# Storing the head parts in their six-product order, with one stack fill a head group, a weights' slice every step, and half of the maxima rows issued by ScalarE

## What was changed

The scratch gets the shape (2, 2, 48 rows, columns): for each of query and key the first three, two and one parts, so a part is stored up to three times. A pair is stored by six transfers in place of one (two in pair 0) and filled by two in place of six. Weights' slices are loaded and cut one a step in steps 0 to 5, and two in step 6, none in step 7. Group 1's maxima rows are issued by ScalarE right behind its copy, on its own queue. From step 0 on, the loads of x and the mask go ahead of the even batch's maxima rows.

```diff
-WEIGHTS_AT = {step: (2 * (step - 4), 2 * (step - 4) + 1) for step in range(4, 8)}
+WEIGHTS_AT = {step: (step,) if step < PAIRS - 2 else (step, step + 1) for step in range(PAIRS - 1)}
...
-    scratch = nc.dram_tensor("parts_scratch", (2, 10 * DK, H * 2 * P), BF16, kind="Internal").ap()
+    scratch = nc.dram_tensor("parts_scratch", (2, 2, QROWS, H * 2 * P), BF16, kind="Internal").ap()
...
 def store_parts(k):
...
-    for m, n in ((PARTS, 2 * PARTS), (0, PARTS)) if k == 0 else ((0, 2 * PARTS),):
-        sp.wait_ge(s_parts, k + 2 if n - m > PARTS else 1 if m else 2)
-        sp.dma_start(scratch[k % 2, m * DK:n * DK].rearrange("(n d) (h t) -> (d h) n t", d=DK, h=H),
-                     qk_parts[:, k % 2, m:n]).then_inc(s_scratch[k % 2], 16)
+    for w in (1, 0):
+        sp.wait_ge(s_parts, k + 2 if k else 2 - w)
+        row = 0
+        for n in (3, 2, 1):
+            parts = qk_parts[:, k % 2, 2 * PARTS - n:] if w else qk_parts[:, k % 2, 0:n]
+            sp.dma_start(scratch[k % 2, w, row * DK:(row + n) * DK].rearrange("(n d) (h t) -> (d h) n t",
+                                                                             d=DK, h=H), parts)\
+                .then_inc(s_scratch[k % 2], 16)
+            row += n
...
 def fill_stack(k):
...
-    for n in (3, 2, 1):
-        for g in range(2):
-            fill_rows_of(sp, k, g, n)
+    for g in range(2):
+        heads = slice(g * GROUP * 2 * P, (g + 1) * GROUP * 2 * P)
+        sp.dma_start(stack[64 * g:64 * g + QROWS, k % STACK_RING].rearrange("r w h t -> r w (h t)"),
+                     scratch[k % 2, :, :, heads].rearrange("w r x -> r w x"))\
+            .then_inc(s_stack[k % STACK_RING], 16)
...
 def fill_max_rows(b):
-    for g in range(2):
-        row, part = 64 * g + QROWS, PARTS * GROUP * g
-        sp.dma_start(stack[row:row + PARTS, b // 2 % STACK_RING, 0, :, t],
-                     max_t[part:part + PARTS * GROUP, b % 2, :]).then_inc(s_c_row[b % 2], 16)
+    sp.dma_start(stack[QROWS:TROWS, b // 2 % STACK_RING, 0, :, t],
+                 max_t[0:PARTS * GROUP, b % 2, :]).then_inc(s_c_row[b % 2], 16)
...
+                if j >= 0 and j + 5 < PAIRS:
+                    load_x(j + 5)
+                    load_mask(j + 5)
                 if batch_exists(2 * j + 2):
                     fill_max_rows(2 * j + 2)
-                if 3 <= j + 5 < PAIRS:
+                if j < 0 and 3 <= j + 5:
                     load_x(j + 5)
-                if 2 <= j + 5 < PAIRS:
+                if j < 0 and 2 <= j + 5:
                     load_mask(j + 5)
...
 def copy_max_t(b):                                # ScalarE
...
+    act_e.wait_ge(s_c_t_sb, b + 1)
+    act_e.dma_start(stack[64 + QROWS:64 + TROWS, b // 2 % STACK_RING, 0, :, b % 2 * P:b % 2 * P + P],
+                    max_t[PARTS * GROUP:, b % 2, :]).then_inc(s_c_row[b % 2], 16)
```

More of the change, by code:

```diff
@@ L286, in stored @@
         def stored(k):
-            return 16 * (k // 2 + 1) + (16 if k % 2 == 0 else 0)
+            return 96 * (k // 2 + 1)
         def act_of(n):
@@ L299, in high_half @@
             return x.bitcast(BF16).rearrange("p g (n two) -> p g n two", two=2)[:, :, :, 1]
[L301 to L308, removed]
         block = ctx.enter_context(nc.Block())
@@ L326, in store_parts @@
                 if k >= 2:
-                    sp.wait_ge(s_stack[(k - 2) % STACK_RING], 96 * ((k - 2) // STACK_RING + 1))
-                for m, n in ((PARTS, 2 * PARTS), (0, PARTS)) if k == 0 else ((0, 2 * PARTS),):
-                    sp.wait_ge(s_parts, k + 2 if n - m > PARTS else 1 if m else 2)
-                    sp.dma_start(scratch[k % 2, m * DK:n * DK].rearrange("(n d) (h t) -> (d h) n t", d=DK, h=H),
-                                 qk_parts[:, k % 2, m:n]).then_inc(s_scratch[k % 2], 16)
+                    sp.wait_ge(s_stack[(k - 2) % STACK_RING], 32 * ((k - 2) // STACK_RING + 1))
+                for w in (1, 0):
[7 more added lines that the diff above has]
+                        row += n
             def fill_stack(k):
@@ L1068, in scores @@
                 if b % 2 == 0 and h == 0:
-                    pe.wait_ge(s_stack[k % STACK_RING], 96 * (k // STACK_RING + 1))
+                    pe.wait_ge(s_stack[k % STACK_RING], 32 * (k // STACK_RING + 1))
                 for n in range(G):
```

## The computation

```python
def layer(x, ctx, mask):                         # x, ctx: (16, 128, 128)
    x = x + tanh(g_xattn) * xattn(layernorm(x), ctx, ctx, mask)
    return x + tanh(g_ffn) * moe(layernorm(x))

def xattn(query, key_in, value, mask):           # 16 heads of 8
    q, k, v = (split_heads(a @ w.T + b) for ...)
    scores = einsum('bhqd,bhkd->bhqk', q, k) / sqrt(8)
    attn = softmax(where(mask == 0, -1e9, scores))
    return merge(attn @ v) @ w_out.T + b_out

def moe(x):                                      # 8 experts and a shared one, 176 hidden each
    s = softmax(x @ gate_w.T); idx = top_k(s + gate_b, 2); rw = s at idx, else 0
    h = silu((x @ w1 + b1) * (x @ w3 + b3))      # of every expert
    return sum_e rw[e] * (h @ w2 + b2) + shared_expert(x)
```

## Baseline

| what | value |
|---|---|
| time, median of 3 (lowest to highest) | 282.44 us (282.31 to 282.7) |
| the profiled execution: its own time, its span | 285.32 us, 283.5 us |
| PE busy | 227.8 us (80%) |
| DVE busy | 189.5 us (67%) |
| ACT busy | 167.7 us (59%) |
| POOL busy | 144.7 us (51%) |
| DMA queue q1 (issued by SyncE) | 30.19 MB, 37.3% of 16 engines |
| first and last matmul of the scores, L1072 | 22.4 us, 124.3 us |
| first matmul of the expert stage, L1227 | 139.2 us |
| mean granted TensorE clock | 0.901 |

### Its profile

One profiled execution on the slowest core, in us unless ns is written; L12 is line 12 of the kernel. 1 busy time (PEld: TensorE's weight loads), 2 busy tenths in 40 slices (PEclk: granted clock), 3 DMA queues, 4 the chain that ended last, 5 costly groups with the idle time before them and its releaser, 6 DMA issues. The chain is left out here.

```text
span 283.5 us, 5819 instructions
## 1 busy us (share of the span) xinstructions
PE 227.8 (80%) x2024; PEld 160.3 (57%) x2024; DVE 189.5 (67%) x388; ACT 167.7 (59%) x317; POOL 144.7 (51%) x177
## 2 busy tenths in 40 slices
PE   1627697949896979986578695987999899999973
PEld 0313345636573647564355473855778688878842
DVE  7465548845994975785336464679976977689971
ACT  2211144734674754766627465888669788888860
POOL 5883131413543361816604756455457677777650
PEclk9985559977999996999779999998899999999995
DMA  7345545545536464114602313203354165323401
GB/s 229 100 136 161 134 152 140 173 131 156 166 99 183 137 175 135 50 47 97 106 0 79 108 63 90 75 0 104 87 138 128 40 151 160 100 75 108 119 0 37
DMA packets 28237, 30.96 MB, mean 109 GB/s; under 512 B 4208, under 2 KB 20848, under 8 KB 28208
## 3 DMA queue, kind: packets, MB, share of 16 engines
q1 hardware_dynamic: 27712, 30.19, 37.3%
q10 hardware_dynamic: 496, 0.40, 0.4%
HBM read 25.07 MB, written 4.26 MB: 103 GB/s over the span
## 5 line engine op out<-in xcount | busy, mean ns | idle before, releaser
L533 POOL TENSOR_TENSOR hid_lo<-xin,hid_hi 128x512 fp32r<-128x512 f32 x50 | 72.8, 1460 | 50.2 <-ACT hid_hi L708 50.1
L795 DVE TENSOR_REDUCE neg_max<-score_banks 128x8 f32<-128x1024 f32 x32 | 39.0, 1219 | 18.7 <-PE score_banks L1072 18.7
L974 DVE SCALAR_TENSOR_TENSOR xin<-act,ecols_sb,weight_rows 128x512 f32<-128x512 f32 x44 | 43.8, 996 | 7.6 <-ACT act L703 3.7
L958 DVE SCALAR_TENSOR_TENSOR stack<-score_banks,ecols_sb,stack 128x512 f32<-128x512 f32 (+1 forms) x35 | 26.1, 747 | 22.8 <-ACT stack L696 12.4
L585 ACT ACTIVATE probs<-prob_banks 128x1024 f32<-128x1024 f32 x32 | 32.4, 1013 | 13.9 <-PE prob_banks L1085 13.9
L708 ACT ACTIVATE hid_hi<-xin 128x512 fp32r<-128x512 f32 x52 | 32.5, 624 | 8.0 <-DVE xin L974 8.0
L703 ACT ACTIVATE act<-stack 128x512 f32<-128x512 f32 x48 | 30.0, 626 | 1.8 <-ACT weight_t L627 1.2
L696 ACT ACTIVATE stack<-prob_banks,ecols_sb 128x512 f32<-128x512 f32 x32 | 21.9, 684 | 15.4 <-PE prob_banks L1229 15.4
L1239 PE MATMUL bank<-hid_hi,we_hi 128*128 128x512 f32 x52 | 22.1, 424 | 4.1 <-ACT y_t L713 2.8
L1245 PE MATMUL bank<-hid_lo,we_hi 128*128 128x512 f32 x52 | 21.6, 416 | 1.9 <-POOL hid_lo L533 1.6
L1072 PE MATMUL score_banks<-stack 48*128 48x128 bf16 x256 | 14.6, 243 | 9.4 <-DMA stack<-parts_scratch 9.4
(11 more groups left out here) (143 smaller groups left out, 570.6 us busy)
## 6 DMA issues: line engine op xcount, KB each, us to landing
weight_rows<-routing_scratch SPq DMA_DIRECT2D x16, 256.0 KB, 3.4
stack<-parts_scratch SPq DMA_DIRECT2D x16, 192.0 KB
parts_scratch<-qk_parts SPq DMA_DIRECT2D x7, 384.0 KB, 3.8
we_in<-experts SPq DMA_DIRECT2D x7, 312.0 KB, 3.8
xin<-xc SPq DMA_DIRECT2D x8, 256.0 KB, 3.4
mask_in<-mk SPq DMA_DIRECT2D x8, 256.0 KB, 3.7
stack<-parts_scratch SPq DMA_DIRECT2D x16, 128.0 KB
weight_rows<-routing_scratch SPq DMA_DIRECT2D x8, 224.0 KB, 3.1
```

Source lines behind the costliest of these rows:

```text
L533: pool.tensor_tensor(hid_lo[:, n % HID_RING], hid[:, n % HID_SLOTS], hid_hi[:, n % HID_RING], ALU.subtract).then_inc(s_hid_lo, 1)
L795: dve.tensor_reduce(neg_max[:, b % 2, :, 0, G * h:G * h + G], score_banks[:, :, :].rearrange("p g (h k) -> p g h k", h=G), AX.X, ALU.max, ...
L958: dve.scalar_tensor_tensor(z[0:i, k], z1_bank[k][0:i], ecols_sb[0:i, 0, m:m + 1], z3[0:i, k], ALU.add, ALU.mult).then_inc(s_z, 1)
L974: dve.scalar_tensor_tensor(hid[:, k], act_of(n), ecols_sb[:, 2, m:m + 1], rows_m, ALU.add, ALU.mult).then_inc(s_hid, 1)
```

## A guess before measuring

It took TensorE's waits for SyncE's queue, and for GpSimd's last we_lo slice at the hand-over, as the time to win: 1.3 + 4.5 - 2 + 3.0 = 6.8 us, so 275.6 us, 8 in 10 between 270.5 and 281.5.

## Measured

Run time went up by 3.3%.

| | before | after |
|---|---|---|
| time, median (lowest to highest) of 4 runs | 282.57 us (282.31 to 283.59) | 291.90 us (290.39 to 294.43) |
| ratio to before, 95% interval | | 1.033 (1.026 to 1.041) |
| the profiled execution: its own time, its span | 285.32 us, 283.5 us | 294.43 us, 292.6 us |
| first and last matmuls of the scores | 22.36 and 124.17 us | 23.79 and 133.30 us |
| last attention transposes, first expert matmul | 135.73 and 139.25 us | 145.39 and 145.53 us |

What follows compares the result with a forecast made beforehand.

Steps and rivals of the forecast that it cites:

- the opening: TensorE's wait for the first stack, 6.6 us: stores end 1.2 us later, two fills issue 3.0 us faster; counted 1.3 us gained.
- the middle: Attention steps: TensorE's waits for maxima rows (5.6 us) and stacks (2.8 us) mostly go; 4.5 us gained, 2 us given back.
- the hand-over: From last attention transposes to experts: with no slice left in step 7, TensorE starts the experts about 3 us earlier.
- the 2 us that were given back: Middle: loss counted for doubled stores, weights' loads in steps 0 to 3, and an issue in ScalarE's stream per batch.
- The 4.5 us: Middle: gain from a shorter SyncE queue and ScalarE taking half of the maxima rows, out of 5.6 and 2.8 us waits.
- The price put on ScalarE's own issues: Middle: an issue in ScalarE's own stream for each batch, one of three items in the 2 us given back.
- strongest counter-case: SyncE's queue: stores and slice delay maxima rows and fills 1.3 us in eight steps; about 288.5 us, slower given 0.14.

## Review

### Why the kernel became slower, and the prediction with it

The forecast was 275.6 us, between 270.5 and 281.5; measured were 291.9 us after 282.6. The sum had been 1.3 us gained in the opening, 4.5 gained and 2 lost in the middle, 3.0 gained at the hand-over.

**The main cause** of the 9.3 us is an order in SyncE's queue, at the junction of two parts of the change. The change loads the weights in slices, one in nearly every step, and stores the parts of a pair by six transfers and no longer by one. Each step's slice is issued behind these six stores, about 4 us later, counted from when the parts are ready, than it would be behind one. ScalarE copies the slice early in its step, ahead of an exponential and of the cut of the next parts, so it waited 13.5 us for slices (2.3 us before the change) and TensorE 15.1 us for exponentials (1.3 us before). The late cut delays the next stores and so the next slice, which closes a cycle: four turns of it took 57.5 us, where the same steps had taken 50.3 us. With nothing altered but the slice's load issued ahead of the stores, the kernel took 280.4 us, 0.986 of the kernel before, with the same bytes and the same work, and the four turns 50.7 us. With the slices put back to where they had been it took 1.009; with the slices moved in the old kernel, which has one store, 0.991. Neither part alone costs the 3.3%. Read from one profiled execution each (us; the clock is the granted one from the first to the last scores):

| kernel | first to last scores | clock there | first expert matmul to end |
|---|---|---|---|
| before | 101.8 | 0.83 | 144.3 |
| changed | 109.5 | 0.94 | 147.1 |
| changed, maxima rows all issued by SyncE | 109.4 | 0.78 | 143.8 |
| changed, `we_lo` at the end of GpSimd's step | 106.0 | 0.95 | 143.3 |
| changed, slices back in their old steps | 101.5 | 0.89 | 143.7 |
| changed, slices and maxima rows back | 101.6 | 0.92 | 144.1 |
| before, slices moved | 99.0 | 0.97 | 145.6 |
| changed, slice's load ahead of the stores | 98.2 | 1.00 | 144.0 |

**The opening, predicted 1.3 us earlier, measured 1.4 us later** (first scores at 22.36 and 23.79 us). The six stores did end later, so that the fills began 1.2 us later, and these were issued in 0.8 us in place of 4.5, as said. The step that failed is that issue time saved is time won: before, the last of the six fills was issued at 20.09 us and its stack was in use 2.3 us later, because the first ones could move while the others were being issued (the DMA engines moved 135 GB/s in that stretch of 4.5 us, and nothing in the 0.8 us after). Two fills of 384 KB issued at once took 6.2 us from the last issue to use, and 6.1 us to land in the median. A shorter issue only uncovered the transfer, which was not less.

**The middle, predicted 2.5 us better, measured 7.7 us worse** (101.8 to 109.5 us from the first to the last scores). The forecast took 4.5 us won from shorter waits and gave 2 us back. The waits did shrink: those for maxima rows fell from 5.6 to 0.3 us, and the 2.8 us for later stacks went. The step that failed is the 2 us that were given back for doubled stores, for "weights' loads in steps 0 to 3" and for ScalarE's issues: the loads were costed as traffic and work, and not by what they stand behind in the queue and what stands behind them in ScalarE's stream. Their place in the queue alone made this stretch 11.3 us longer (109.5 us against 98.2 with the load first, in one profiled execution of each).

The 4.5 us are not borne out either: with the slices back in their old steps those waits were 2.1 us in place of 8.4, and the stretch was 0.3 us shorter, as TensorE waited 8.9 us for exponentials instead of 1.3. With the load first the stretch was 3.6 us shorter than before, but the old kernel with moved slices gained 2.8 us there too, both at a higher granted clock, so how much of this the shorter queue earned is not shown. The price put on ScalarE's own issues was not the matter either: with all maxima rows issued by SyncE again the kernel took 291.2 us.

The Trainium skill's page "DMA: Bandwidth & Descriptors", section "Anatomy of one DMA — SWDGE (gpsimd) path", says of transfers that "any semaphore wait happens on the issuing sequencer before dispatch". The trace of SyncE's queue agrees: GpSimd ended the parts at 78.23 us, the stores were issued from 78.30, and the slice, which needs neither, at 82.62. From its own issue to landing a slice of 312 KB took 3.8 us in the median before the change and 3.6 after.

**The forecast's strongest counter-case, 288.5 us, had the right place and the wrong victim.** It named 768 KB of stores and a slice in one queue, but held that maxima rows and fills would suffer. TensorE lost 0.3 us to maxima rows. It was the slice that suffered.

**The hand-over, predicted 3.0 us better for having no slice left to cut in the last step, measured so**: the gap between the last attention transposes and the experts went from 3.1 us to nothing. In the profiled execution the expert stage then took 2.8 us longer, at a granted clock of 0.75 and 0.79 in two stretches that had run at 1.00. With the slice's load put first that stage took 144.0 us (144.3 before the change), so the gain of the hand-over stands when the rest is mended.

In sum, between the two profiled executions: 1.4 us in the opening, 7.7 us to the last scores, 0.5 us to the last transposes, 3.4 us won at the hand-over and 2.8 us lost behind it, so 9.0 us of the 9.1 us between the spans.

**What stays open**: with the slices back in their old place the rest of the change still costs 0.9%, and 1.9% when the maxima rows are SyncE's too. In the two profiles the first scores come 1.2 and 1.7 us later than before the change; the rest isn't located. It was not tried whether the six stores or the moved loads of x and the mask make this.

### What to carry to other kernels

Before you move a load to another step, write down what its queue issues ahead of it and which of the waits there depends on it through other engines. If its consumer works in program order ahead of something critical, issue the load ahead of the waits that it doesn't need: that one swap was worth 11.5 us here. And count time saved in issuing transfers as won only where the data isn't what ends last.

### What the runs showed of the hardware

- Six fills of 64 to 192 KB, issued over 4.5 us, were in use 2.3 us behind the last issue. Two of 384 KB, issued in 0.8 us, took 6.2 us from there. The same bytes were in use 6.8 us (before) and 7.0 us (after) from the first fill's issue.
- Transfers issued by ScalarE took 0.73 us each of its stream, and it was idle for 0.86 us ahead of the exponential behind one. Over 16 of them this cost nothing that could be measured with the slices spread (291.2 us without, 291.9 with), and where the slices were back the ratio was 1.009 with them and 1.019 without, with intervals that overlap. The Trainium skill's page "DMA: Bandwidth & Descriptors", section "Issuing engines are not separate DMA queues", says that issuing from several engines saves only the sequencer's time to issue. The runs are in line with this: without ScalarE's issues TensorE waited 4.0 us for maxima rows and 9.3 us for stacks in that pair of kernels, with them 2.0 and 7.6 us.
- 3.15 MB more in the changed kernel (34.11 against 30.96 MB moved) did not show in the time once the order was right: 280.4 us, though the DMA engines were busy for 0.91 of the time from 45 to 62 us there (0.44 before the change).
- In two kernels that differ only in who issues group 1's maxima rows, the attention steps took 109.4 us at a granted clock of 0.78 and 109.5 us at 0.94: where the chain of transfers and copies sets the pace, the clock did not show in the time of these two.
